# A gated cross-attention and mixture-of-experts block: one maximum over two banks, another ring of banks, another order of loads

## Chip, cores and metric

The kernel runs on all 8 cores of one Trainium2 chip, one batch element per core; no data passes between cores. The time is the device time of the slowest core, in microseconds. Before the change the median of three runs is 457.43 us (454.09 to 488.82).

## What is computed

Per core: x [512 x 256] and a context [512 x 256], in float32. Four blocks follow one another, each on a layer norm of the running x, each added to it with a gate tanh(g):

```
x = x + tanh(g_xattn[0]) * cross_attention(layernorm(x), ctx, mask)     # layer 0
x = x + tanh(g_ffn[0])   * transformer_block(layernorm(x))              # layer 1 + "swiglu"
x = x + tanh(g_xattn[1]) * cross_attention(layernorm(x), ctx)           # layer 2
x = x + tanh(g_ffn[1])   * gelu_experts_top2(layernorm(x))              # "lora"
```

The attentions have 16 heads of width 16 over 512 queries and 512 keys: softmax(q k / 4) v, then an output projection. Layer 0 masks keys. The transformer block holds RMS norm, self-attention (layer 1), RMS norm and 8 SwiGLU experts of width 512 with top-2 gates; all experts are computed for all tokens. The last block has 8 gelu experts of rank 64, top-2.

## The kernel before

**Precision.** Operands are split in a rounded high part and the low rest, and products are made of three passes (high x high, high x low, low x high), which brings back float32 accuracy.

**Attention.** The heads are taken in 8 pairs; the two heads of a pair are the two "sides" of a step. A step is one pair and one tile of 128 rows, so a layer has 32 steps. The scores are computed twice. `score` (L824; `score_alone`, L808, for the first pair or two of a layer, before the stacks have arrived) gives [128 queries x 512 keys] for each side, and VectorE takes the negated maximum of each side (L1339). After four steps POOL splits a pair's maxima in two parts (L576, L578), TensorE transposes them (task "N", L699), ScalarE or VectorE copies them out to `max_rows` (L1048), and a DMA of two issues (`load_max`, L450) puts them as two more rows under the query stack. `score_again` (L853), `LAG` = 8 steps behind, gives the scores transposed, [128 keys x 512 queries], the maximum subtracted by those rows; ScalarE takes exponentials to `probs` (L1130), and `weigh` (L896) multiplies by the values.

**Stacks.** For `score` and `score_again` the parts of a head's queries or keys must lie under each other on the partitions. 24 DMAs per layer (`start_stack`, L371) move them from `qk_part`; SyncE issues them (in layer 0 ScalarE issues the 3 of one side of the first keys). Rows for masks and maxima come from `fill_rows` by `set_rows` (L438).

**Banks.** PSUM has 8 banks. The first scores go round banks 0 to 3 for the first 12 maxima, then 0 to 2; a step waits for the maxima of the banks that it reuses (`wait_for_bank`). The second scores go round banks 3, 4 and 6 (from exponential 52 on 2, 4, 6 and 3). The weighing has bank 5. Projections of values, transposed maxima and the later transposes ("O", "OT") share bank 7.

**Order.** Each engine's program is written out by hand, step by step. In step i TensorE does `score(i)`, the transposed maxima if due (`N_AT`, steps 5, 9, 13, ...), clock-keeping matmuls if listed (`keep_clock`, L859: products of the identity that nobody reads), `score_again(i - 8)`, `weigh(i - 9)`, then value tiles, biases or the output's transposes. ScalarE in step i: the copy of transposed maxima, the exponentials of step i - 8, then copies of tasks. VectorE: the two maxima, then its tasks. SyncE: loads; `set_rows`; the layer's stack transfers; then `load_max` for pairs 0 to 7 in turn. Each engine's instructions and each queue's DMA issues go in program order, and waits are on semaphores.

**Start.** SyncE loads the first constants, mask, context, three weights of layer 0, the other constants and three output weights, without a wait; ScalarE loads x first. POOL makes `fill_rows` of the mask in five instructions (L521 to L528), then the low parts of the weights (L514), then clears `v_aug`. VectorE does the norm of x. Before its first tasks TensorE keeps its clock by `WARM_AT_FIRST`.

Of the kernel before, what the change touches and what calls it, by code (L numbers as in the profile page):

```python
# [11 lines left out]
F32 = mybir.dt.float32  # L12
# [4 lines left out]
ALU = mybir.AluOpType  # L17
# [3 lines left out]
P = 128  # L21
# [13 lines left out]
MASKED = -1e8 / SCALE  # L35
RSQRT_SEED, RSQRT_GAIN, RSQRT_OFFSET = 0x5F1FFFF9, 0.703952253, 2.38924456
# [8 lines left out]
SIDES = 2  # L45
# [17 lines left out]
V_AT = {0: (4, 5, 6, 7), 1: (3, 4, 6, 7)}  # L63
# [22 lines left out]
M_BACK = [min((b for b in range(1, u + 1) if M_BANK[u - b] == M_BANK[u]), default=None) for u in range(UNITS)]  # L86

WIDE_FROM = 52
E_BANK = [(3, 4, 6)[e % 3] if e < WIDE_FROM else (2, 4, 6, 3)[(e - WIDE_FROM) % 4] for e in range(UNITS)]
E_BACK = [min((b for b in range(1, e + 1) if E_BANK[e - b] == E_BANK[e]), default=None) for e in range(UNITS)]  # L90
# [7 lines left out]
WARM_CLOSING_BANK = 3  # L98
# [5 lines left out]
               ("wg", NC * E1), ("g", 4), ("bg", 1), ("iota", 8), ("pair_pick", max(DIRECT)), ("fill_pick", 3), ("fold", E0),  # L104
# [41 lines left out]
def shared_schedule():  # L146
# [14 lines left out]
    for layer in range(LAYERS):  # L161
# [12 lines left out]
        for i in sorted(at):  # L174
            at[i] = [(kind, k, X_BANK) for kind, k in at[i]]
# [26 lines left out]
def build(nc, ins, out_d):  # L202
# [143 lines left out]

    STACK_DMAS = SIDES * (len(Q_ORDER) + len(K_ORDER))


    STACKED_BY_ACT = [(0, 1)]  # L350

    def stack_sides(layer, op, c, by_act):

        if c == 0 and (layer, op) in STACKED_BY_ACT:
            return (1,) if by_act else (0,)
        return () if by_act else (0, 1)

    def start_stack(eng, layer, op, c, part, by_act):
# [8 lines left out]
        for r in range(len(order)):  # L367
            for side in stack_sides(layer, op, c, by_act):
                if order[r] == part:
# [3 lines left out]
                                  ).then_inc(stack_loaded[c], 16)  # L373

# [53 lines left out]
    def _(sp):  # L428
        def load_stack(layer, op, c):
            for part in range(2):  # L430
                start_stack(sp, layer, op, c, part, False)
# [10 lines left out]
        def load_max(layer, i):  # L442

# [4 lines left out]
            for side in range(SIDES):  # L448
                row = HALF * side + max_row(layer)
                sp.dma_start(q_stack[row:row + 2, i, :].rearrange("r (t q) -> r t q", t=NT).bitcast(F32),  # L450
                             max_rows[2 * NT * side:2 * NT * side + 2 * NT, :].bitcast(F32)).then_inc(max_loaded[i], 16)
# [12 lines left out]
        for kind in KINDS_W:  # L464
            start_weights(sp, 0, kind)
        sp.dma_start(consts[:, CONST_FIRST:], ins["consts"][:, CONST_FIRST:]).then_inc(rest_loaded, 16)
        for n in range(LAYERS):
            sp.dma_start(wo[:, n], ins["att_w"][n, 3]).then_inc(wo_loaded, 16)

        ones = slice(FILL_AT + 2, FILL_AT + 4)  # L470
        for layer in range(LAYERS):
            if layer == 0:

                sp.wait_ge(fill_made, 5)
# [18 lines left out]
            for i in range(PAIRS):  # L493
                load_max(layer, i)
# [15 lines left out]
    def _(pool):  # L510
# [6 lines left out]
        rows = slice(0, FILL_AT + 4)  # L517
        pick = const("fill_pick", rows)
        pool.wait_ge(mask_loaded, 16)
        pool.wait_ge(const_loaded, 16)  # L520
        pool.tensor_scalar(fill_f[rows, :], mask_b[rows, :], -MASKED, MASKED, ALU.mult, ALU.add).then_inc(fill_made, 1)  # L521
        pool.wait_ge(fill_made, 1)
        pool.tensor_copy(fill_rows[rows, :], fill_f[rows, :]).then_inc(fill_made, 1)
        pool.wait_ge(fill_made, 2)
# [119 lines left out]
    def _(pe):  # L644
# [132 lines left out]
        def wait_for_bank(layer, i):  # L777
# [752 lines left out]
```

## Time and profile before

| | |
|---|---|
| runs | 457.43 us median (454.09 to 488.82) |
| profiled execution | 459.96 us; span of its slowest core, 3, 458.2 us |
| spans of the cores | 433.4 to 458.2 us |
| TensorE busy (core 3) | 432.2 us, 94% |
| VectorE busy | 289.1 us, 63%, of it the maxima 123.3 us |
| ScalarE busy | 203.7 us, 44%, of it the exponentials 103.9 us |
| POOL busy | 129.9 us, 28% |
| mean granted TensorE clock | 0.911 on core 3, 0.976 on core 1 |

Stages of core 3: start and layer 0 to 107 us, layer 1 to 212, the SwiGLU experts to 355, layer 2 to 432, the last block to the end.

How to read it: PE is TensorE's matmuls, PEld its weight loads, DVE VectorE, ACT ScalarE, POOL GpSimd, SPq and ACTq the DMA issues of SyncE and ScalarE. L1339 is a line of the kernel. In a timeline a row is start, duration, engine, line, operation, output and input, count, and in brackets the idle time before it and what ended that. A float32 matmul appears as two instructions, one for each of its passes. In the window rows the busy time of each engine is followed by the granted clock (1.00 is full rate), the share of time that the DMA engines were busy, and GB/s. The chain of waits is followed back from the last instruction to what released each step.

### The profile page before, as it was taken

How to read it: one execution, taken by the hardware profiler on the slowest of the kernel's cores; microseconds unless marked ns; L12 is line 12 of the kernel's file. 1: busy time of each engine (PE TensorE's matmuls, PEld its weight loads, DVE VectorE, ACT ScalarE, POOL GpSimd, SP SyncE). 2: the span in 40 equal slices, each digit the busy share in tenths (PEclk: the TensorE clock that was granted, in tenths of full speed). 3: DMA queues.
4: the chain of work that ended last, by engine and by line, in shares of the span. 5: the costliest groups of instructions: out<-in, count | busy, mean ns of one | idle time of the engine just before them, and what ended most of it. 6: DMA issues, size and time to landing. Idle time of an engine off the chain costs nothing.

```text
span 458.2 us, 7282 instructions; the slowest of 8 cores (433.4 to 458.2 us)
## 1 busy us (share of the span) xinstructions
PE 432.2 (94%) x2744; PEld 284.4 (62%) x2744; DVE 289.1 (63%) x547; ACT 203.7 (44%) x381; POOL 129.9 (28%) x150
## 2 busy tenths in 40 slices
PE   5969999999979999999999999999999989999997
PEld 4645334348643333457788888888889754444876
DVE  5673568525755545525797777777776698882355
ACT  2311568852315545866552243233311408886342
POOL 4604314002101110033654554463431024200002
PEclk9975579999985555999999999999999999999999
DMA  8670100040641100018003033030024230000001
GB/s 218 164 197 5 48 25 4 3 142 3 160 118 47 26 1 2 3 65 347 1 3 121 18 139 137 0 139 2 8 85 118 60 105 4 3 2 2 1 1 46
DMA packets 11670, 29.47 MB, mean 64 GB/s; under 512 B 1748, under 2 KB 3924, under 8 KB 10612
## 3 DMA queue, kind: packets, MB, share of 16 engines
q1 hardware_dynamic: 9860, 24.95, 17.5%
q10 hardware_dynamic: 1776, 4.06, 3.0%
q8 instruction: 22, 0.36, 0.3%
q14 instruction: 12, 0.10, 0.1%
HBM read 18.52 MB, written 0.52 MB: 42 GB/s over the span
## 4 chain that ended last, share of the span: by engine, by line
PE 85%; DVE 5%; ACT 3%; DMA 2%; SPq 2%; issue 2%; POOL 0%; DVEq 0%; ACTq 0%
PE ps L916 19%; PE ps L896 14%; PE ps L933 10%; PE ps L853 9%; PE ps L824 8%; PE ps L859 5%; PE ps L676 4%; PE ps L688 2%; PE ps L808 2%; ACT probs L1130 2%; SPq L371 2%; PE ps L705 1%; PE ps L872 1%; DVE neg_max L1339 1%; PE ps L716 1%
## 5 line engine op out<-in xcount | busy, mean ns | idle before, releaser
L1339 DVE TENSOR_REDUCE neg_max<-ps 128x1 f32<-128x512 f32 x192 | 123.3, 686 | 56.6 <-PE ps L824 51.1
L1130 ACT ACTIVATE probs<-ps 128x512 f32<-128x512 f32 x192 | 103.9, 595 | 58.8 <-PE ps L853 58.8
L896 PE MATMUL ps<-probs,v_aug 128*32 128x256 f32 x768 | 71.0, 453 | 1.3 <-ACT probs L1130 1.3
L1164 ACT ACTIVATE o_t<-ps 128x512 f32<-128x512 f32 x32 | 19.1, 598 | 81.2 <-PE ps L916 81.2
L853 PE MATMUL ps<-stacks 50*128 50x512 f32 (+1 forms) x192 | 50.3, 524 | 3.7 <-ACT probs L1130 3.7
L824 PE MATMUL ps<-stacks 48*128 48x512 f32 (+1 forms) x152 | 46.0, 601 | 3.9 <-DMA stacks<-qk_part 3.3
L859 PE MATMUL ps<-consts 128*128 128x128 f32 x276 | 43.2, 299 | 6.6 <-DMA consts<-in_consts 3.6
L576 POOL CAST max_parts<-neg_max 128x8 fp32r<-128x8 f32 x24 | 4.6, 190 | 153.6 <-DVE neg_max L1339 153.6
L916 PE MATMUL ps<-x_part,stacks 128*128 128x512 f32 x192 | 46.6, 392 | 0.0
L916 PE MATMUL ps<-x_part,odd_space 128*128 128x512 f32 x192 | 46.5, 391 | 0.0
L859 PEld LDWEIGHTS ps<-consts 128*128 128x128 f32 x276 | 38.4, 208 | 11.4 <-DMA consts<-in_consts 3.6
L824 PEld LDWEIGHTS ps<-stacks 48*128 48x128 f32 (+1 forms) x152 | 17.5, 227 | 41.3 <-DVE neg_max L1339 29.8
L896 PEld LDWEIGHTS ps<-probs,v_aug 128*32 128x32 f32 x768 | 16.9, 116 | 37.3 <-issue 20.3
L916 PEld LDWEIGHTS ps<-x_part,stacks 128*128 128x128 f32 x192 | 35.1, 188 | 7.2 <-ACT x_part L1034 0.2
L916 PEld LDWEIGHTS ps<-x_part,odd_space 128*128 128x128 f32 x192 | 35.1, 188 | 6.7
L853 PEld LDWEIGHTS ps<-stacks 50*128 50x128 f32 (+1 forms) x192 | 21.6, 221 | 17.2 <-ACT probs L1130 9.3
L933 PEld LDWEIGHTS ps<-stacks,qk_part 128*128 128x128 f32 x192 | 25.0, 191 | 1.6 <-POOL qk_part L617 0.4
L933 PE MATMUL ps<-stacks,qk_part 128*128 128x256 f32 x192 | 25.6, 283 | 0.0
L933 PE MATMUL ps<-odd_space,odd_hid 128*128 128x256 f32 x128 | 25.1, 282 | 0.0
L933 PEld LDWEIGHTS ps<-odd_space,odd_hid 128*128 128x128 f32 x128 | 20.8, 191 | 0.5
L808 PE MATMUL ps<-qk_part,odd_space 64*128 64x512 f32 x120 | 19.3, 426 | 1.2 <-DVE neg_max L1339 0.8
L1270 DVE RECIPROCAL rec<-ps 128x16 f32<-128x16 f32 x12 | 3.1, 258 | 26.6 <-PE ps L705 26.6
(174 smaller groups left out, 593.6 us busy)
## 6 DMA issues: line engine op xcount, KB each, us to landing
stacks<-qk_part SPq DMA_DIRECT2D x69, 128.0 KB, 2.9
probs<-in_exp_w SPq DMA_DIRECT2D x5, 1536.0 KB, 6.9
raw<-in_exp_w SPq DMA_DIRECT2D x2, 1536.0 KB, 7.5
w_raw<-in_att_w ACTq DMA_DIRECT2D x6, 256.0 KB, 2.7
raw<-in_exp_w ACTq DMA_DIRECT2D x1, 1536.0 KB, 8.0
raw<-in_lora_w SPq DMA_DIRECT2D x2, 512.0 KB, 3.9
w_raw<-in_att_w SPq DMA_DIRECT2D x3, 256.0 KB, 8.4
wo<-in_att_w SPq DMA_DIRECT2D x3, 256.0 KB, 9.1
```

The source lines that it names most:

```text
L371: eng.dma_start(dst[row:row + SHARED_ROW - 2:3, CP * c:CP * c + CP, :].bitcast(F32), qk_part[HALF * side:HALF * side + HALF, op, part, c, ...
L676: last = pe.matmul(out, w_part[wp][:, m, c, tile(i)], data[ap][:, c, :], start=(n, c) == (0, 0), stop=(n, c) == (K_PIECES - 1, NC - 1))
L808: last = pe.matmul(banks[side], q_alone[at, pair, qp, t * P:t * P + P], qk_part[at, 1, kp, 0, :], start=n == 0 and not MASKED_LAYER[layer] ...
L824: pe.matmul(ps[:, M_BANK[SIDES * i + side], :], q_stack[at, pair, t * P:t * P + P], k_stack[at, pair, :], start=True, stop=True).then_inc( ...
L853: pe.matmul(ps[:, E_BANK[SIDES * i + side], :], k_stack[at, pair, kt * P:kt * P + P], q_stack[at, pair, :], start=True, stop=True).then_in ...
L859: pe.matmul(ps[:, bank, 0:P], ident, ident, start=True, stop=True)
L896: last = pe.matmul(ps[at:at + VW, PV_BANK, cols], v_aug[:, kt, SIDES * pair + side, :], probs[:, (NT * pair + kt) % PROBS, side, QH * half ...
L916: last = pe.matmul(dst[:, f % 2, :], part(e, wp, which)[:, c * FF + f * P:c * FF + f * P + P], x_part[ap][:, c, :], start=k == 0, stop=k == 5)
L933: last = pe.matmul(ps_y[:, t % 2, 0:D], hid_part[e % 2][ap][:, f, t * P:t * P + P], part(e, wp, 2)[:, f * D:f * D + D], start=k == 0, stop ...
L1130: act.activation(probs[:, slot, side, :], ps[:, E_BANK[SIDES * e + side], :], ACT.Exp, scale=SCALE).then_inc(exped, 1)
L1164: act.activation(silu[:, f % 2, :], ps_g[:, f % 2, :], ACT.Silu).then_inc(silu_made, 1)
L1339: dve.tensor_reduce(neg_max[:, pair % 2, side, t:t + 1], ps[:, M_BANK[SIDES * i + side], :], AX.X, ALU.max, negate=True).then_inc(maxed, 1)
```

## The change

- **Maxima.** One `tensor_reduce` reads both sides' banks, [128 x 2 x 512], and counts 2. The first scores use four banks, two neighbours for a step, in all 32 steps; a step waits for the maxima two steps back.
- **Banks.** Exponentials share the ring of banks 4, 5 and 6 with the transposed maxima of pairs 1 to 7, in the order of their use (`exp_ring`); from exponential 52 on the ring is 2, 6, 4, 5. Each user waits for its predecessor in its bank. Weighing moves to bank 7, "O" and "OT" to bank 3, where the first "O" waits for all maxima of the layer.
- **Pair 0's maxima** go to the query stack by two DMA issues of ScalarE, right after its copy; SyncE does pairs 1 to 7.
- **Stacks of layer 0.** ScalarE issues the four transfers of the first queries' high part after taking those queries, and none of the keys.
- **Loads.** ScalarE issues x, then the key and query weights. SyncE issues constants, mask and context, waits for the context, and then issues the value weights, the other constants and the output weights.
- **Fill rows** are one VectorE instruction ahead of the norm (with new constants `fill_levels`); POOL's five are gone, and POOL clears `v_aug` first.
- **Weights.** Keys' and queries' high parts are made after the context's high parts, the values' after the first transposes of x; the first pass of a projection waits for the high weights alone.
- **Value tiles** of layer 0 one step earlier each.
- **Clock keeping** at the start 7, 4, 1 in place of 9, 3, 2; three in place of two before a layer's first second scores; two in place of one in steps 5 to 7 of layer 2.

```diff
-V_AT = {0: (4, 5, 6, 7), 1: (3, 4, 6, 7)}
+V_AT = {0: (3, 4, 5, 6), 1: (3, 4, 6, 7)}
-PV_BANK = 5
+PV_BANK = 7
+O_BANK = 3
+SPARE_BANK = 5
 X_BANK = 7
-FOUR_UNTIL = 12
-M_BANK = [(0, 1, 2, 3)[u % 4] if u < FOUR_UNTIL else (0, 1, 2)[u % 3] for u in range(UNITS)]
...
+M_BANK = [u % 4 for u in range(UNITS)]
...
+def exp_ring():
+    users, banks = [], {}
+    for i in range(SCORE_STEPS):
+        if i + LAG in N_AT:
+            users.append(("N", N_AT.index(i + LAG)))
+        users += [("E", SIDES * i), ("E", SIDES * i + 1)]
+    wide = users.index(("E", WIDE_FROM))
+    for k, user in enumerate(users):
+        banks[user] = (4, 5, 6)[k % 3] if k < wide else WIDE_BANKS[(k - wide) % 4]
...
-WARM_AT_FIRST = {"C": 9, "T": 3, "K": 2}
+WARM_AT_FIRST = {"C": 7, "T": 4, "K": 1}
-WARM_STEPS = ({}, {1: 1, 2: 1, 5: 1}, {i: 1 for i in range(LAG)})
+WARM_STEPS = ({}, {1: 1, 2: 1, 5: 1}, {i: 1 + (i > 4) for i in range(LAG)})
...
# SyncE
+                sp.wait_ge(ctx_loaded, 16)
+                start_weights(sp, 0, "V")
+                sp.dma_start(consts[:, CONST_FIRST:], ins["consts"][:, CONST_FIRST:]).then_inc(rest_loaded, 16)
+                for n in range(LAYERS):
+                    sp.dma_start(wo[:, n], ins["att_w"][n, 3]).then_inc(wo_loaded, 16)
+                sp.wait_ge(fill_made, 1)
-                sp.wait_ge(fill_made, 5)
...
-            for i in range(PAIRS):
+            for i in range(1, PAIRS):
                 load_max(layer, i)
...
# TensorE
                     if i == 0 and (wp, ap) == (0, 0):
                         pe.wait_ge(x_act, x_act_of(source))
+                        pe.wait_ge(w_high, 3 * stage + m + 1)
+                    if i == 0 and (wp, ap) == (1, 0):
                         pe.wait_ge(w_low, 3 * stage + m + 1)
...
         def wait_for_bank(layer, i):
-            backs = [u + 1 - M_BACK[u] for u in (SIDES * i, SIDES * i + 1) if M_BACK[u]]
-            if backs:
-                pe.wait_ge(maxed, UNITS * layer + max(backs))
+            if i >= 2:
+                pe.wait_ge(maxed, UNITS * layer + SIDES * (i - 1))
...
+            for side in range(SIDES):
+                wait_for_ring(layer, ("E", SIDES * i + side))
             if i + LAG in NO_WEIGHING:
-                keep_clock(2, E_BANK[SIDES * i])
+                keep_clock(3 if i == 0 else 2, E_BANK[SIDES * i])
...
# ScalarE
                 act.dma_start(x_res[:, :, :], tiles_of(ins["x"])).then_inc(x_loaded, 16)
+                for kind in KINDS_W[:2]:
+                    start_weights(act, 0, kind)
...
                     take(layer, "N", N_AT.index(i))
+                    if i == N_AT[0]:
+                        act.wait_ge(x_act, x_act_of((layer, "N", 0)))
+                        start_max(act, layer, 0)
...
# VectorE
+                dve.tensor_scalar(fill_rows[rows, :], mask_b[rows, :], levels[:, 0:1], levels[:, 1:2],
+                                  ALU.mult, ALU.add).then_inc(fill_made, 1)
                 norm(0, x_res, lambda t: dve.wait_ge(x_loaded, 16))
...
-                    for side in range(SIDES):
-                        n = UNITS * layer + SIDES * i + side
-                        dve.wait_ge(scored, n + 1)
-                        dve.tensor_reduce(neg_max[:, pair % 2, side, t:t + 1],
-                                          ps[:, M_BANK[SIDES * i + side], :], AX.X, ALU.max,
-                                          negate=True).then_inc(maxed, 1)
+                    dve.wait_ge(scored, UNITS * layer + SIDES * (i + 1))
+                    bank = M_BANK[SIDES * i]
+                    dve.tensor_reduce(neg_max[:, pair % 2, :, t], ps[:, bank:bank + SIDES, :], AX.X, ALU.max,
+                                      negate=True).then_inc(maxed, SIDES)
```

## Rows read from the trace of the kernel before

**Rows 1.** Spans and mean granted clocks of the cores.
```profile
core 1: 433.4 us, clock 0.976
...
core 3: 458.2 us, clock 0.911
```

**Rows 2.** Windows of core 3: length, busy us (PE, PEld, DVE, ACT, POOL), clock, DMA.
```profile
28.40:62.50 34.10, 32.27 (x135) 15.63 (x135) 16.23 (x26) 11.36 (x25) 9.16 (x14) 0.50 0.18 54
...
134.20:182.00 47.80, 46.19 (x239) 17.13 (x239) 23.45 (x37) 22.79 (x45) 7.04 (x14) 0.50 0.07 18
182.00:214.90 32.90, 31.35 (x248) 18.27 (x246) 14.98 (x43) 22.88 (x43) 8.30 (x10) 1.00 0.33 127
363.80:430.00 66.20, 62.84 (x504) 30.54 (x504) 45.94 (x77) 41.27 (x81) 12.16 (x21) 1.00 0.09 26
```

**Rows 3.** Window of core 1 in layer 1, same columns.
```profile
125.80:132.60 6.80, 6.56 (x31) 2.70 (x31) 2.58 (x4) 3.13 (x7) 0.00 (x0) 0.50 0.15 40
```

**Rows 4.** Chain of waits of core 3, layer 1: start, us, what.
```profile
132.67 0.66 SPq L450
...
133.37 1.75 DMA stacks<-gates_t
```

**Rows 5.** Timeline of core 3 around that wait: start, us, instruction.
```profile
115.98 16.64 SPq L371 DMA_DIRECT2D stacks<-qk_part  x24
...
127.93 0.27 ACT L1048 ACTIVATE gates_t<-ps 16x128 fp32r<-16x128 f32 x1 [0.72 <-PE ps L699]
...
135.16 1.22 PE L859 MATMUL ps<-consts 128*128 128x128 f32 x4 [2.97 <-DMA stacks<-gates_t]
```

**Rows 6.** The same wait on core 5, then on core 6, from their TensorE timelines.
```profile
121.84 1.08 PE L859 MATMUL ps<-consts 128*128 128x128 f32 x4 [2.46 <-DMA stacks<-gates_t]
...
127.09 1.23 PE L859 MATMUL ps<-consts 128*128 128x128 f32 x4 [3.39 <-DMA stacks<-gates_t]
```

**Rows 7.** Window of core 7 over layer 1's loop.
```profile
118.00:190.00 72.00, 67.37 (x524) 34.85 (x522) 45.08 (x87) 45.62 (x90) 16.12 (x28) 0.95 0.25 81
```

**Rows 8.** Timeline of core 3, full-rate steps of layer 2.
```profile
385.32 6.62 DVE L1339 TENSOR_REDUCE neg_max<-ps 128x1 f32<-128x512 f32 x10 [0.36 <-PE ps L824]
...
386.09 0.50 PE L824 MATMUL ps<-stacks 48*128 48x512 f32 x2
...
386.43 0.39 PE L853 MATMUL ps<-stacks 50*128 50x512 f32 x2
...
386.76 0.64 PE L896 MATMUL ps<-probs,v_aug 128*32 128x256 f32 x8
...
390.47 1.09 ACT L1130 ACTIVATE probs<-ps 128x512 f32<-128x512 f32 x2 [0.20 <-PE ps L853]
...
391.12 0.50 PE L853 MATMUL ps<-stacks 50*128 50x512 f32 x2 [0.51 <-ACT probs L1130]
...
391.72 1.08 ACT L1130 ACTIVATE probs<-ps 128x512 f32<-128x512 f32 x2 [0.16 <-PE ps L853]
```

**Rows 9.** DMA issues of ScalarE's queue: size each, median us to landing.
```profile
stacks<-qk_part ACTq DMA_DIRECT2D x3, 128.0 KB, 4.2
```

**Rows 10.** Groups of instructions of core 3, whole run: count, busy us, mean ns.
```profile
L859 PE MATMUL ps<-consts 128*128 128x128 f32 x276 | 43.2, 299 | 6.6 <-DMA consts<-in_consts 3.6 <-DMA stacks<-gates_t 3.0
...
L1272 DVE TENSOR_TENSOR x_norm<-ps,rec 128x256 f32<-128x256 f32 x12 | 5.1, 424 | 0.4
...
L1245 DVE TENSOR_TENSOR x_part<-ps,x_part 128x512 fp32r<-128x512 f32 x6 | 3.9, 687 | 2.3 <-ACT x_part L1032 2.2
```

**Rows 11.** Timeline of core 3, the start.
```profile
9.10 0.16 DVE L128 SCALAR_TENSOR_TENSOR small<-small 128x4 f32<-128x4 f32 x1
...
9.29 1.22 DVE L130 SCALAR_TENSOR_TENSOR small<-small 128x4 f32<-128x4 f32 x1
...
10.52 6.19 SPq L438 DMA_DIRECT2D stacks<-fill_rows  x4
...
28.93 0.80 PE L824 MATMUL ps<-stacks 50*128 50x512 f32 x2 [3.34 <-DMA stacks<-qk_part]
```

More of the change, by code:

```diff
@@ L81 @@
 EXPERT_AT = 36
-PV_BANK = 5
+PV_BANK = 7
+O_BANK = 3
+SPARE_BANK = 5
 X_BANK = 7
-FOUR_UNTIL = 12
-M_BANK = [(0, 1, 2, 3)[u % 4] if u < FOUR_UNTIL else (0, 1, 2)[u % 3] for u in range(UNITS)]
-M_BACK = [min((b for b in range(1, u + 1) if M_BANK[u - b] == M_BANK[u]), default=None) for u in range(UNITS)]
+M_BANK = [u % 4 for u in range(UNITS)]
 WIDE_FROM = 52
-E_BANK = [(3, 4, 6)[e % 3] if e < WIDE_FROM else (2, 4, 6, 3)[(e - WIDE_FROM) % 4] for e in range(UNITS)]
-E_BACK = [min((b for b in range(1, e + 1) if E_BANK[e - b] == E_BANK[e]), default=None) for e in range(UNITS)]
+WIDE_BANKS = (2, 6, 4, 5)
+def exp_ring():
[7 more added lines that the diff above has]
+        banks[user] = (4, 5, 6)[k % 3] if k < wide else WIDE_BANKS[(k - wide) % 4]
+    last = {}
+    before = {}
+    for user in users:
+        before[user] = last.get(banks[user])
+        last[banks[user]] = user
+    return banks, before
+RING_BANK, RING_BEFORE = exp_ring()
+E_BANK = [RING_BANK["E", u] for u in range(UNITS)]
 WARM = (18, 0, 18)
@@ L174, in shared_schedule @@
         for i in sorted(at):
-            at[i] = [(kind, k, X_BANK) for kind, k in at[i]]
+            at[i] = [(kind, k, O_BANK if kind in ("O", "OT") else RING_BANK.get((kind, k), X_BANK)) for kind, k in at[i]]
         if layer == 1:
@@ L345, in build, with start_stack @@
         "l_high l_low h_made gelu_made s_made gated l_hid_high l_low_pool l_low_dve ly_made out_made gate_w_set")
+    STACKED_BY_ACT = (0, 0, 0, 0)
     STACK_DMAS = SIDES * (len(Q_ORDER) + len(K_ORDER))
[L350 to L358, printed above, removed]
+    def start_stack(eng, layer, op, c, part):
         dst, order = ((q_stack, Q_ORDER), (k_stack, K_ORDER))[op]
@@ L373, in start_stack, with start_max @@
                                   ).then_inc(stack_loaded[c], 16)
+    def start_max(eng, layer, i):
+        for side in range(SIDES):
+            row = HALF * side + max_row(layer)
+            eng.dma_start(q_stack[row:row + 2, i, :].rearrange("r (t q) -> r t q", t=NT).bitcast(F32),
+                          max_rows[2 * NT * side:2 * NT * side + 2 * NT, :].bitcast(F32)).then_inc(max_loaded[i], 16)
     def start_weights(eng, layer, kind):
@@ L430, in load_stack @@
             for part in range(2):
-                start_stack(sp, layer, op, c, part, False)
+                if (layer, op, c, part) != STACKED_BY_ACT:
+                    start_stack(sp, layer, op, c, part)
         def set_rows(stack, row, source):
@@ L447, in load_max @@
                 sp.wait_ge(x_act, x_act_of((layer, "N", i)))
-            for side in range(SIDES):
-                row = HALF * side + max_row(layer)
-                sp.dma_start(q_stack[row:row + 2, i, :].rearrange("r (t q) -> r t q", t=NT).bitcast(F32),
-                             max_rows[2 * NT * side:2 * NT * side + 2 * NT, :].bitcast(F32)).then_inc(max_loaded[i], 16)
+            start_max(sp, layer, i)
         def load_expert(e):
@@ L839, in score_again @@
                     pe.wait_ge(rows_loaded, 16 * (4 + 2 * layer))
[L840 to L847 removed]
+            for side in range(SIDES):
+                wait_for_ring(layer, ("E", SIDES * i + side))
             if i + LAG in NO_WEIGHING:
[L849 removed]
+                keep_clock(3 if i == 0 else 2, E_BANK[SIDES * i])
             rows = max_row(layer) + 2
@@ L854, in score_again, with keep_clock @@
                           start=True, stop=True).then_inc(kq_scored, 1)
-        def keep_clock(matmuls, bank=PV_BANK):
+        def keep_clock(matmuls, bank=SPARE_BANK):
             for _ in range(matmuls):
```

94 lines of the change are left out of this document (42 added, 52 removed).

## The prediction

> **What bounds the kernel now.** I read the spans and clocks of the cores first. Eight cores run the same program on data of the same shape, yet the fastest, core 1, takes 433.4 us and the slowest, core 3, 458.2 [rows 1]; the time is the slowest's. A granted clock of 1.00 is 2.4 GHz and 0.50 is 1.2 GHz, so a core's time at half rate is twice its span times what its clock lacks of 1: 2 x 458.2 x 0.089 = 81.6 us on core 3, 20.8 on core 1. The two then give (458.2 - 433.4) / (81.6 - 20.8) = **0.408 us of span per us at half rate**. At half rate a matmul takes twice as long, so up to 0.5 would be lost, and the waits that remain make it less: the spread between cores is clock.
>
> The windows say where core 3 lost it: 34.1 us in layer 0 and 47.8 us in layer 1, and nothing in layer 2; core 1 has 6.8 us in layer 1 [rows 3]. Then I looked for what TensorE did just before its clock fell. In layer 1 the chain of waits runs through SyncE: the rows of the first pair's maxima are issued at 132.67, the second half at 133.37 and landed 1.75 us later [rows 4]. The timeline around it shows that ScalarE had those rows ready at 127.93 + 0.27 = 128.20, but SyncE was busy issuing 24 stack transfers from 115.98 to 132.62, and `load_max` stands behind them in its queue. TensorE finished its last score at 132.19 and sat idle 2.97 us; its clock, 1.00 until then, was 0.50 from 134.2 [rows 2, 5]. All eight cores have this wait, from 2.46 us (core 5) to 3.39 us (core 6) [rows 6], and none keeps its clock in this layer: core 7, one of the least hit, has a mean of 0.95 from 118 to 190 us [rows 7], which is 7 us at half rate. Layer 2 has the same loop without this wait (its stack transfers are issued earlier) and stays at 1.00.
>
> At full rate a step of the attention loop has three nearly equal bounds [rows 8]. VectorE: ten maxima take 6.62 us, a new one every 0.66, so 1.32 us for two. TensorE: 0.34 from one group's start to the next, 0.33, then the weighing's 0.64, which overlaps a little: about 1.25. The loop between ScalarE and TensorE over the ring of three banks: exponentials start at 390.47 and, with TensorE waiting for nothing but them (its wait of 0.51), again at 391.72: 1.25. At half rate TensorE alone bounds: 239 passes fill 46.19 of 47.8 us [rows 2].
>
> **The change, part by part.** The sum is made on core 3's execution, 459.96 us (span 458.2 and 1.8 around it); that is 2.5 above the median of the runs.
>
> *The first maxima's rows are issued by ScalarE.* They are ready at 128.20. Two issues of 0.66 each: the second starts at about 128.95. Between issue and landing the nearest rows are 1.75 us (the same transfer on an almost idle queue, [rows 4]) and 4.2 us (stack transfers from ScalarE's queue beside SyncE's stream, [rows 9]); so it lands between 130.7 and 133.2, where TensorE arrives at 132.2. Small transfer, busy engines: I take the middle, a rest of 0.3 us, so **-2.7** (bounds -3.0 and -2.0). What ScalarE has behind it, the value tiles of steps 6 and 7, waits up to 1.3 us and is not ready before 129.9 anyway. Next in line for layer 1 are pair 1's rows on SyncE, wanted four steps later, by when SyncE's stream has ended: nothing.
>
> On this hangs the larger term. Without the pause, layer 1 should keep its clock as layer 2 does: 47.8 x 0.408 = **-19.5** (bound on the other side: 0, the clock falls anyway). Every core gains at least its 6.8.
>
> The Trainium skill (DMA: Bandwidth & Descriptors, "Queues, rings and completion order") says that each engine takes the queues it has work for in turn, a packet at a time. By that the rows from ScalarE's queue pass between stack packets rather than behind the stream, which would put the landing at the early end and the term at -3.0; the rows here hold no small transfer in such company.
>
> *One maximum over two banks.* Reads of PSUM by VectorE cost 0.687 us for 512 elements and 0.424 for 256 [rows 10], 1.03 ns per element, so 1024 elements cost 0.687 + 0.526 = 1.21, in place of twice 0.687. VectorE's part of a step falls from 1.32 to about 1.18. But TensorE and the exponentials' loop stand at 1.25, so at most 0.05 to 0.07 of it shows, and not in steps with a transpose, a skipped or a doubled weighing, where TensorE is behind. Of core 3's 96 steps some 14 are at half rate and gain nothing once layer 1 is cured; of the other 82 half gain 0.05: **-2.0** (bounds: 0; and 82 x 0.13 = -10.7 if VectorE were the only bound). The maxima's ring of four banks for all steps lets TensorE score a step further ahead, which is inside this.
>
> *Transposed maxima in the exponentials' ring.* 21 times a step's second score must wait for both exponentials of the step before, and the next step for the 0.27 us copy. ScalarE and TensorE run in step, so those exponentials are over when TensorE gets there; at worst one exponential, 0.54 us, is waited for. 21 x 0.05 = **+1.0** (bounds 0 and +11). Bank 7 for the weighing and bank 3 for the later transposes: their banks are free long before, nothing.
>
> *Extra clock-keeping matmuls.* Three more in layer 2's steps 5 to 7, two passes each at 0.299 [rows 10], one more before each layer's second scores. VectorE's wait covers most: **+0.4** (bounds 0 and +1.8).
>
> *The start.* The fill rows become one VectorE instruction of about 0.6 us ahead of the norm, and it also waits for the mask. POOL's five go, and with them stalls such as VectorE's 1.22 us for a [128 x 4] operation, where the same kind takes 0.16 undisturbed [rows 11]. The key and query weights go to ScalarE's queue behind x, the context sees less traffic, the first key pass waits for the high weights alone. Projections start 1 to 2 us earlier. But step 4 waits for stacks on SyncE's queue (3.34 us idle until 28.93 [rows 11]). SyncE now waits for the context, issues five loads and then the four row transfers that took 6.19 us and ended at 16.71; with one stack issue fewer before it, I put the stacks' landing 0.5 us earlier: **-0.5** (bounds -3 and +1.5). TensorE comes to that wait sooner and waits longer, so layer 0's clock still falls. I leave its 34.1 us, as eight cores draw the slowest again; with 6.8 and 47.8 us, layer 1's extremes, it would be -11 or +6.
>
> Sum: 459.96 - 2.7 - 19.5 - 2.0 + 1.0 + 0.4 - 0.5 = 436.7. A little off for the median below this execution: **436 us**.
>
> **Rivals.** *The clock of layer 1 falls anyway.* The rows land at 133.2 or later, or smaller pauses (ring, first steps) do it too. For it: it falls on all eight cores now. Against: layer 2 has pauses of up to 0.51 us and no fall [rows 2, 8]. Then the 19.5 comes back in part or whole, 439 to 456, around 452 on the slowest of eight. The Trainium skill (TensorE: Matmul & The Clock Gate, "A second HAM failure mode: psum-queue depth-cycling") names cycling through PSUM banks with short pauses as enough to lower the clock; layer 2, which cycles so, speaks against it here.
>
> *The half rate does not end: slower.* In its half-rate stretch TensorE is paced by its own work. If the new waits for both exponentials keep pauses in it, so that the clock doesn't return within layer 1, the 33 us that layer 1 now runs at full rate (182.0 to 214.9) become 33 / (1 - 0.408) = 55.7: 459.96 + 22.7 - 3.7 = 479. It decides from 3.7 / 0.408 = 9 us more at half rate than now. It needs the first rival's cause as well.
>
> *Layer 0 keeps its clock too.* If the stacks land early enough to leave a pause of under 1 us: 436.7 - 34.1 x 0.408 = 423. The issue times of SyncE speak against it.
>
> *The change doesn't move the wait* (the transfer's latency was the wait, not the queue): the 4.5 us between ready and issue exclude it, so it has no case of its own.
>
> **How the numbers follow.** Forecast 0.64, with a range of its own of 429 to 443 (the draw of layer 0 and the unknown costs); clock falls anyway 0.20; half rate stays 0.08; layer 0 cured too 0.08. About 2% (448.3 and 466.6) is what a measurement of this kernel can tell from no change. Faster: 0.64 + 0.08 + the lower quarter of the first rival = 0.76 or so; I say 0.74; within 2% 0.18; slower 0.08. The range 425 to 455 takes in the forecast, most of the first rival and a part of the third.
>
> **What would show it.** Right: SyncE no longer ahead of the first maxima's rows, TensorE's wait at layer 1's first second-score under 1 us, granted clock 1.00 from there to the layer's end on all cores; merged maximum of 1.2 us; full-rate steps at 1.25; layer 0 still with 7 to 48 us at half rate, setting which core is last. Wrong: half rate in layer 1 after a short wait; steps of over 1.32 at full rate; a wait in layer 0 so long or short that its clock differs.

## The result: 442 us, and the profile after

The changed kernel takes **441.98 us** (median of 4 runs, 441.03 to 460.17), the kernel before 458.14 (4 runs) on the same chip. The ratio is **0.967**, with an interval of 0.958 to 0.976; in some executions the cores of one or both dies run longer at a lower clock (the one at 460.17 here), and ratios leave these executions out while medians have them all. The profiled execution took 441.31. The forecast was 436, with 429 to 443 as its own range: right in direction and in its main mechanism, 6 us too low, because three terms of its sum were wrong.

The spans of the cores after, which lay between 433.4 and 458.2 before [rows 1]:

```profile
core 0: 435.5 us, clock 0.988
...
core 2: 439.5 us, clock 0.983
core 3: 439.5 us, clock 0.971
```

The windows of core 3 (us from the span's start; busy time and instructions of PE, PEld, DVE, ACT and POOL; granted clock; DMA share; GB/s), to be held against [rows 2]:

```profile
31.60:52.00 20.40, 18.99 (x74) 9.85 (x72) 8.59 (x8) 6.08 (x15) 6.51 (x8) 0.50 0.20 51
128.20:178.20 50.00, 46.23 (x394) 20.16 (x393) 32.26 (x31) 36.73 (x72) 8.21 (x20) 1.00 0.09 24
354.00:403.00 49.00, 45.06 (x389) 19.59 (x387) 32.12 (x31) 35.54 (x70) 9.43 (x18) 1.00 0.01 3
```

Layer 1 runs at 1.00 from its first step to its last; the same holds on all eight cores, whose clocks stay at 1.00 from 42 to 52 us to the end of the work. Layer 0 still falls, for 10.2 to 20.5 us (6.8 to 34.1 before). The timeline of core 3 shows what became of the wait in layer 1 (start, duration, instruction, and in brackets the idle time before it):

```profile
124.44 0.27 ACT L1064 ACTIVATE gates_t<-ps 16x128 fp32r<-16x128 f32 x1 [0.72 <-PE ps L709]
...
124.74 1.30 ACTq L393 DMA_DIRECT2D stacks<-gates_t  x2
...
128.18 0.49 PE L847 MATMUL ps<-stacks 48*128 48x512 f32 x2
...
128.60 0.74 PEld L875 LDWEIGHTS ps<-consts 128*128 128x128 f32 x6 [0.24 <-DMA stacks<-gates_t]
128.60 0.94 PE L875 MATMUL ps<-consts 128*128 128x128 f32 x6
129.46 0.50 PE L869 MATMUL ps<-stacks 50*128 50x512 f32 x2
...
131.29 0.50 PE L869 MATMUL ps<-stacks 50*128 50x512 f32 x2 [0.88 <-ACT probs L1148]
```

The rows are ready at 124.71 and ScalarE issues them at 124.74; in [rows 5] they were ready at 128.20 and went out at 132.67 behind SyncE's 24 stack transfers. TensorE's matmuls go from score to identity products to second score (L869) without a pause; a weight load waits 0.24 us for the rows. The pause of 0.88 us before the next second score is new: every core has one at this place in layers 1 and 2, and the clock stays at 1.00 through all sixteen.

**Where the time went, stage by stage.** From the timelines, the median of the eight cores in us. A "loop" is the stretch from the first to the 32nd second score of a layer; all kernels below are in it, so that the experiments can refer to it. The half-rate column gives the range over the cores.

| kernel | first score that needs stacks | from it to the first second score, layer 0 | loop 0 | the same wait in layer 1 | loop 1 | first eight steps of layer 2 | loop 2 | half rate in layer 0; in layer 1 |
|---|---|---|---|---|---|---|---|---|
| before | 30.1 | 14.6 | 46.2 | 4.5 | 53.9 | 12.1 | 46.3 | 7-34; 7-48 |
| after | 31.8 | 13.9 | 48.1 | 1.3 | 48.8 | 11.6 | 48.7 | 10-20; 0 |
| e1: after, rows by SyncE | 31.8 | 14.1 | 48.1 | 5.2 | 56.0 | 11.6 | 48.4 | 14-31; 10-51 |
| e2: before, rows by ScalarE | 30.0 | 15.0 | 46.2 | 1.1 | 46.5 | 12.0 | 46.3 | 10-24; 0 |
| e3: before, filler in the wait | 30.1 | 16.0 | 47.5 | 3.9 | 46.9 | 12.1 | 46.3 | 10-34; 0-44 |
| e4: after, two maxima | 32.0 | 13.4 | 48.0 | 1.3 | 48.8 | 11.8 | 48.7 | 7-14; 0 |
| e5: after, loads as before | 29.2 | 13.9 | 48.0 | 1.3 | 48.5 | 11.6 | 48.4 | 7-31; 0 |
| e6: e2 with the ring | 29.7 | 14.4 | 51.9 | 1.1 | 49.7 | 12.0 | 50.9 | 7-41; 0-27 |
| e7: e2 with fillers | 29.5 | 12.1 | 46.2 | 1.1 | 46.5 | 12.0 | 46.3 | 0-27; 0 |
| e8: after, own bank | 31.9 | 13.4 | 45.8 | 1.3 | 46.3 | 11.6 | 46.3 | 7-14; 0 |
| e9: e8 with e5 | 28.4 | 13.5 | 45.8 | 1.3 | 46.0 | 11.6 | 46.0 | 3-34; 0 |
| e10: e9 with fillers | 30.2 | 10.6 | 45.8 | 1.3 | 46.0 | 11.6 | 46.0 | 0; 0 |
| e11: e10, two maxima | 30.5 | 10.6 | 45.8 | 1.3 | 46.0 | 11.8 | 46.0 | 0; 0 |
| e12: after, once more | 32.6 | 13.9 | 48.0 | 1.3 | 48.8 | 11.6 | 48.7 | 7-14; 0 |

The experts (139.2) and the stages between (19.7, 13.7, 14.9, 9.7, 32.0) are the same in before and after. On core 3 the account in the order of the columns is +0.9, -2.8, -1.6, -3.3, -15.0, -0.4 and +2.4, with +0.2 for the wait between the last two, and 19.5 in all by the last matmul (455.2 to 435.7); core 3 of before was the core with the most half rate. So the wait and the clock of layer 1 gave some 18 to 20 us, and **every loop at full rate became 2.4 us longer** (46.3 to 48.7), which nothing in the forecast had. The merged maximum itself is as short as forecast; two rows of the page of before, then the same two of after (count, busy us, mean ns, idle before and its releaser):

```profile
L1339 DVE TENSOR_REDUCE neg_max<-ps 128x1 f32<-128x512 f32 x192 | 123.3, 686 | 56.6 <-PE ps L824 51.1
...
L824 PEld LDWEIGHTS ps<-stacks 48*128 48x128 f32 (+1 forms) x152 | 17.5, 227 | 41.3 <-DVE neg_max L1339 29.8
```

```profile
L1362 DVE TENSOR_REDUCE neg_max<-ps 128x2 f32<-128x1024 f32 x96 | 117.4, 1225 | 41.3 <-PE ps L847 32.2
...
L847 PEld LDWEIGHTS ps<-stacks 48*128 48x128 f32 (+1 forms) x152 | 14.6, 189 | 31.9 <-issue 25.2
```

1225 ns for 1024 elements in place of 2 x 686, and of the 41.3 us that the score's weight load stood idle before, VectorE released 29.8; now, of 31.9, "issue", that is nothing visible, leads with 25.2. That VectorE was relieved and the loop grew is the question of the experiments.

### The profile page after: what moved, and what is told of

It reads as the page before. It is cut to its first block, busy times and chain, and to the rows that moved or that the text cites. A ratio compares the mean times of both kernels' runs of the same rounds, so it can differ in the third digit from the quotient of the medians.

```text
span 439.5 us, 7360 instructions; the slowest of 8 cores (435.5 to 439.5 us)
## 1 busy us (share of the span) xinstructions
PE 408.2 (93%) x2752; PEld 280.4 (64%) x2752; DVE 281.7 (64%) x452; ACT 203.7 (46%) x381; POOL 125.5 (29%) x145
## 4 chain that ended last, share of the span: by engine, by line
PE 84%; ACT 4%; DMA 4%; DVE 3%; issue 2%; SPq 2%; DVEq 0%; ACTq 0%
PE ps L932 20%; PE ps L912 11%; PE ps L949 10%; PE ps L869 8%; PE ps L847 7%; PE ps L875 7%; ACT probs L1148 3%; PE ps L684 3%; PE ps L831 3%; PE ps L696 3%; DMA h_res<-in_ctx 2%; SPq L386 2%; DMA stacks<-qk_part 2%; PE ps L717 1%; PE ps L668 1%
## 5 line engine op out<-in xcount | busy, mean ns | idle before, releaser
L1362 DVE TENSOR_REDUCE neg_max<-ps 128x2 f32<-128x1024 f32 x96 | 117.4, 1225 | 41.3 <-PE ps L847 32.2
L912 PE MATMUL ps<-probs,v_aug 128*32 128x256 f32 x768 | 60.1, 390 | 1.3 <-ACT probs L1148 1.3
L869 PE MATMUL ps<-stacks 50*128 50x512 f32 (+1 forms) x192 | 45.2, 464 | 8.1 <-ACT probs L1148 7.3
L875 PE MATMUL ps<-consts 128*128 128x128 f32 x284 | 43.0, 293 | 5.8 <-DMA consts<-in_consts 3.9
L932 PE MATMUL ps<-x_part,odd_space 128*128 128x512 f32 x192 | 46.5, 391 | 0.0
L875 PEld LDWEIGHTS ps<-consts 128*128 128x128 f32 x284 | 38.1, 202 | 11.4 <-DMA consts<-in_consts 3.9
L847 PE MATMUL ps<-stacks 48*128 48x512 f32 (+1 forms) x152 | 38.2, 499 | 5.0 <-DMA stacks<-qk_part 5.0
L847 PEld LDWEIGHTS ps<-stacks 48*128 48x128 f32 (+1 forms) x152 | 14.6, 189 | 31.9 <-issue 25.2
L869 PEld LDWEIGHTS ps<-stacks 50*128 50x128 f32 (+1 forms) x192 | 19.4, 183 | 23.2 <-issue 10.0
L912 PEld LDWEIGHTS ps<-probs,v_aug 128*32 128x32 f32 x768 | 15.7, 108 | 27.5 <-ACT probs L1148 16.6
```

The costliest lines, as they stand in the source:

```text
L847: pe.matmul(ps[:, M_BANK[SIDES * i + side], :], q_stack[at, pair, t * P:t * P + P], k_stack[at, pair, :], start=True, stop=True).then_inc( ...
L869: pe.matmul(ps[:, E_BANK[SIDES * i + side], :], k_stack[at, pair, kt * P:kt * P + P], q_stack[at, pair, :], start=True, stop=True).then_in ...
L875: pe.matmul(ps[:, bank, 0:P], ident, ident, start=True, stop=True)
L912: last = pe.matmul(ps[at:at + VW, PV_BANK, cols], v_aug[:, kt, SIDES * pair + side, :], probs[:, (NT * pair + kt) % PROBS, side, QH * half ...
L932: last = pe.matmul(dst[:, f % 2, :], part(e, wp, which)[:, c * FF + f * P:c * FF + f * P + P], x_part[ap][:, c, :], start=k == 0, stop=k == 5)
L1362: dve.tensor_reduce(neg_max[:, pair % 2, :, t], ps[:, bank:bank + SIDES, :], AX.X, ALU.max, negate=True).then_inc(maxed, SIDES)
```

## Experiments

**Theories.** A: layer 1's gain is the issue by ScalarE alone, through the clock; the merged maximum brings nothing, and the ring costs the 2.4 us of each loop. Rival B: the merged maximum and the ring of four banks carry part of the gain. For the lost 2.4 us: A1, the ring as such (the transposed maxima take one turn in it every four steps); A2, only that a step's first score waits for both banks. For the clock: C1, the pause makes it fall; C2, the mix of work in the loop does.

**e1, undone in the changed kernel.**

```
-            for i in range(1, PAIRS):
+            for i in range(PAIRS):
                 load_max(layer, i)
...
-                    if i == N_AT[0]:
-                        act.wait_ge(x_act, x_act_of((layer, "N", 0)))
-                        start_max(act, layer, 0)
```

> The changed kernel, with the rows of the first pair's maxima issued by SyncE again, behind the 24 stack transfers. Theory (the queue makes the wait, the wait makes the clock fall): TensorE waits 2.5 to 3.5 us again ahead of layer 1's first second-score on every core, every core falls to 1.2 GHz there for 7 to 48 us, and the slowest core ends 3 + 7 to 19 us later, 450 to 462 us. Rival (the new ring and the other loads changed the clock): no fall in layer 1, only about 3 us more, 445 us.

463.38 us in the profiled execution and 467.38 in the next (all four: 463.38 to 491.03), against 449.72 to 453.55 of the kernel before on the same chip. Two rows of core 4's timeline and one of its windows:

```profile
130.98 1.37 SPq L393 DMA_DIRECT2D stacks<-gates_t  x2
133.52 1.34 PEld L875 LDWEIGHTS ps<-consts 128*128 128x128 f32 x6 [3.44 <-DMA stacks<-gates_t]
```

```profile
132.00:184.00 52.00, 49.07 (x257) 18.55 (x261) 23.70 (x20) 23.92 (x48) 7.45 (x16) 0.52 0.06 17
```

The wait is back and so is the half rate, on all eight cores. Without the issue by ScalarE the rest of the change is slower than the kernel before.

**e2, that part alone in the kernel before**: the same `start_max` and the same two edits, nothing else.

> The kernel before, with only the rows of the first pair's maxima issued by ScalarE. Theory: the wait in layer 1 is under 0.5 us, the granted clock stays 1.00 there on all cores, and the full-rate loop keeps the 46.3 us per layer of before, so it is faster than the changed kernel as well: 432 to 440 us. Rival: the gain came from the parts together, and this alone gives less than half of it, over 448 us.

437.27 us (5 runs), ratio 0.967 [0.959, 0.976]; the profiled execution 435.02, 6.3 below that of the whole change. Layer 1 is at 1.00 on all cores, loops 46.2 to 46.5. One window, of core 3:

```profile
122.00:170.00 48.00, 45.98 (x393) 20.39 (x392) 34.73 (x57) 35.82 (x71) 8.23 (x20) 1.00 0.12 34
```

The ratio is that of the whole change, to its own measurements of the kernel before, so the difference between the two rests on the spans: 428.6 to 433.2 here, 435.5 to 439.5 in after, and 435.7 to 440.5 on this same chip in e4, which is after with two maxima. **B falls: one part gives all the gain, and the other parts together cost some 6 us.**

**e3, the pause made shorter, not removed** (kernel before):

```
+            if layer == 1 and i == 0:
+                keep_clock(FILLER)          # FILLER = 6
```

> The kernel before, with six identity products of TensorE (twelve passes, about 2.6 us at full rate) in the wait of layer 1; the rows still land late. Theory (the pause makes the clock fall, not the late rows): clock 1.00 through layer 1 on most or all cores, the wait's 3 us stays, so 3 us behind the kernel in which ScalarE issues the rows: 435 to 444 us. Rival (the clock falls for another reason, such as the mix of work in the loop): half rate in layer 1 as before, 454 to 460 us.

451.17 us (10 runs), ratio 0.996 [0.989, 1.004]. The wait that was left on cores 1, 4 and 2, and their windows 134 to 182 us:

```profile
129.59 0.71 PE L862 MATMUL ps<-consts 128*128 128x128 f32 x4 [0.95 <-DMA stacks<-gates_t]
...
134.79 0.71 PE L862 MATMUL ps<-consts 128*128 128x128 f32 x4 [1.73 <-DMA stacks<-gates_t]
...
126.64 0.71 PE L862 MATMUL ps<-consts 128*128 128x128 f32 x4 [1.30 <-DMA stacks<-gates_t]
```

```profile
134.00:182.00 48.00, 46.21 (x396) 20.89 (x395) 31.05 (x53) 37.40 (x72) 10.67 (x21) 1.00 0.08 24
...
134.00:182.00 48.00, 45.10 (x381) 19.05 (x385) 31.66 (x52) 35.37 (x69) 7.84 (x18) 0.96 0.06 19
...
134.00:182.00 48.00, 47.12 (x288) 17.58 (x280) 26.57 (x42) 26.79 (x53) 7.84 (x18) 0.60 0.05 13
```

Four cores kept their clock (0.95, 0.97, 1.12, 1.26), four lost it (0.93, 1.30, 1.60, 1.73) for 3.4 to 44.4 us. The work is the same on all of them, so the mix of work alone (C2) does not decide, and the wait of 2.46 to 3.39 us, after which all eight fell, is what changed: C1. Around 1 us it is a draw. With eight cores, of which the slowest counts, half of them saved gave no gain that the measurement can tell. Two cores also fell in layer 2's first steps, for 3.4 and 23.9 us, which no core did in the profile of before.

**e4, two maxima again in the changed kernel**: the loop over sides with two `tensor_reduce` of 512.

> The changed kernel, with the two sides' maxima taken by two VectorE instructions again; banks, ring and loads as changed. Theory (at full rate the loop of TensorE, ScalarE and the weighing takes 1.30 to 1.31 us a step, so VectorE's part of 1.18 or 1.32 hardly shows): 0 to 2 us slower, at most 0.02 us a step where VectorE's 1.32 passes 1.31. Rival (VectorE was the bound and the merged maximum paid for the ring): 0.1 us a step and more, 8 us or more slower.

The profiled execution took 442.28 against 441.31. All loops are equal (48.0, 48.8, 48.7), and on core 1 in layer 2 each interval between exponentials is, to 0.01 us. Only layer 2's first eight steps, where the maxima have no exponentials beside them, differ: 11.8 against 11.6. That is all that the merged maximum brings.

**e5, the order of the first loads as before** (all weights on SyncE's queue, no wait for the context ahead of them).

> The changed kernel, with the loads in the order of before: SyncE issues key, query and value weights, the other constants and the output weights without waiting for the context, ScalarE loads x alone. Theory (the new order makes mask, context and the stack transfers later): mask and context land 1 to 3 us earlier, TensorE's first score over a stack starts at 28 to 30 us in place of 30 to 33, and the time falls by 1 to 3 us, to 439 to 441. Rival (the later first score comes from the fill rows on VectorE or the longer wait for stacks): no change beyond 0.5 us, or slower.

Seven cores have spans of 432.0 to 435.2 (after: 435.5 to 439.5); the eighth drew 30.7 us at half rate in layer 0, took 442.9 and set the time (444.69 profiled, 443.55 in the next; after had 441.03 to 442.65). So spans fell by some 3 us and the time did not. The first score that needs stacks starts at 29.2, not 31.8. Two pieces of core 2's chain in after, and the first of them in e5:

```profile
1.64 9.19 DMA h_res<-in_ctx
...
26.18 6.73 DMA stacks<-qk_part
```

```profile
1.64 7.06 DMA h_res<-in_ctx
```

The same transfer, issued at the same time, takes 2 us longer where ScalarE's queue carries two weight matrices beside it. One pair of cores is not enough for a size (x itself took 7.1 and 4.3 us on them). Over the five profiles with the loads of after the first transpose of the context starts at 10.4 to 10.9 (median of cores), over the nine with those of before at 9.4 to 10.5, on average 0.8 earlier.

What the time did not gain lies in layer 0's clock. A core's whole time at half rate is twice its span times what its clock lacks of 1: in the executions that the ratios take, it was over 30 us on none of 64 cores of after, e4, e8 and e12 (at most 28.2), and on 6 of 64 of e2, e5 and e9 (30.4 to 38.4), which have the loads of before. In e1, with the loads of after, one core had 30.7 in layer 0, so the new order does not exclude it; whether it makes the long falls rarer, and by what, no run shows.

**e6, the ring alone**: e2 with the transposed maxima in the exponentials' banks (3, 4, 6) and the joint wait.

```
-            if backs:
-                pe.wait_ge(exped, UNITS * layer + max(backs))
+            for side in range(SIDES):
+                wait_for_ring(layer, ("E", SIDES * i + side))
```

> The kernel before with two parts of the change: ScalarE issues the first rows, and the transposed maxima of pairs 1 to 7 share the ring of three banks (3, 4, 6) with the exponentials, each user waiting for its predecessor. Two maxima, other banks, loads and clock keeping as before. Theory (the ring costs the full-rate loop 2.5 us a layer): first to 32nd exponential of a layer 48.7 us in place of 46.2, so 6 to 8 us over the kernel without the ring: 442 to 446. Rival (the ring costs what the prediction had, 1 us in all, and the rest comes from banks or order): 436 to 439.

458.07 us (11 runs), ratio 1.006 [0.998, 1.014], where e2 had 0.967. Up to the last six steps of a layer the intervals are those of after (on core 1 in layer 2, us: e2 1.24 1.30 ... 2.20 ... 1.88; e6 and after 1.80 1.31 ... 2.44 ... 2.43), but for one of 1.60 in after that e6, with 1.30, has not. **So the ring with its joint wait, not the merged maximum, is what the loops lost.** The last steps are a fault of this experiment, not of the change: my order of the four wide banks gives unit 53 the bank of unit 51. It shows something of its own, though, in core 2's timeline and the window behind it:

```profile
401.61 1.09 ACT L1169 ACTIVATE probs<-ps 128x512 f32<-128x512 f32 x2 [0.86 <-PE ps L889]
402.83 0.50 PE L889 MATMUL ps<-stacks 50*128 50x512 f32 x2 [1.32 <-ACT probs L1169]
```

```profile
403.60:407.00 3.40, 3.40 (x26) 1.45 (x22) 0.68 (x2) 1.11 (x3) 0.00 (x0) 0.50 0.00 0
```

A pause of 1.32 us after one of 0.51 in the loop, and seven of eight cores fell there in layer 2. The same two pauses end the loops of layers 0 and 1, where five and three of eight fell: 15 of 24 in all. Without them this work stays at 1.00 (layer 2 of e2). One core (6) also fell in layer 1 after the pause of 0.88 us, which the seven others and all those of after, e4, e5 and e12 came through.

**e7, e2 with identity products in layer 0's pauses**: four ahead of the first score, eight ahead of the first that needs stacks.

> The kernel before with ScalarE issuing the first rows, and in layer 0 four identity products ahead of the first score and eight (16 passes, 3.4 us at full rate) ahead of the first score over a stack. Theory (the pause there makes layer 0's clock fall): half rate in layer 0 falls from 10 to 24 us to under 7 on most cores, 3 to 6 us faster: 430 to 434. Rival (the clock falls there in any case, by the gaps between value tiles and biases): half rate as before and 0 to 2 us slower.

438.33 us (4 runs, lowest 431.43), ratio 0.958 [0.928, 0.988]. Four cores kept their clock from 14 us on; the others fell at 35 to 37 us, for 3.4, 3.4, 6.8 and 27.3. By then the wait for the stacks was over; pauses between value tiles lie there, which no filler covered (0.94 and 0.47 us on core 2). The longest was 0.80 to 1.05 us on the cores that fell and 0.84 to 0.95 on those that did not: a draw again.

**e8, the ring with separate waits** (changed kernel):

```
-            for side in range(SIDES):
-                wait_for_ring(layer, ("E", SIDES * i + side))
+            wait_for_ring(layer, ("E", SIDES * i))
             if i + LAG in NO_WEIGHING:
                 keep_clock(3 if i == 0 else 2, E_BANK[SIDES * i])
...
             for side in range(SIDES):
+                if side:
+                    wait_for_ring(layer, ("E", SIDES * i + side))
```

> The changed kernel, in which each of a step's two second scores waits for the user of its own bank alone, where both waits stood ahead of both matmuls. Theory (both exponentials of the step before are waited for once a transposed maximum is in the ring): in the steps without weighing the interval between exponentials falls from 2.44 to 2.2 us and after a transpose from 1.31 to 1.25; 1 to 4 us faster, 438 to 441. Rival (the loop over weighing and exponentials sets the pace, the ring's wait only where it blocks the identity products): under 0.5 us.

The loops are 45.8, 46.3, 46.3: all 2.4 us are back, and spans are 427.2 to 432.6 (profiled execution 434.42 against 441.31). The pause of 0.88 us is gone as well. **A2, not A1.** The kernel before waited for both banks in front of both scores, too, but without transposed maxima in the ring the later of the two was the first exponential of the step before. What the wait does is to be seen where a step has no weighing. Core 1 of the changed kernel in layer 2:

```profile
366.36 1.08 ACT L1148 ACTIVATE probs<-ps 128x512 f32<-128x512 f32 x2 [0.22 <-PE ps L869]
...
367.23 0.28 PE L709 MATMUL ps<-consts,max_parts 128*16 128x128 f32 x1
...
367.56 0.52 PEld L875 LDWEIGHTS ps<-consts 128*128 128x128 f32 x4 [0.24 <-ACT probs L1148]
367.59 0.68 PE L875 MATMUL ps<-consts 128*128 128x128 f32 x4
...
368.20 0.50 PE L869 MATMUL ps<-stacks 50*128 50x512 f32 x2
...
368.80 1.08 ACT L1148 ACTIVATE probs<-ps 128x512 f32<-128x512 f32 x2 [0.51 <-PE ps L869]
```

and the same kind of step on core 1 of e8:

```profile
360.93 1.09 ACT L1149 ACTIVATE probs<-ps 128x512 f32<-128x512 f32 x2 [0.21 <-PE ps L870]
...
361.77 0.28 PE L709 MATMUL ps<-consts,max_parts 128*16 128x128 f32 x1
...
361.89 0.61 PE L876 MATMUL ps<-consts 128*128 128x128 f32 x4
...
362.43 0.50 PE L870 MATMUL ps<-stacks 50*128 50x512 f32 x2
...
363.02 1.58 ACT L1149 ACTIVATE probs<-ps 128x512 f32<-128x512 f32 x3 [0.19 <-PE ps L870]
```

In after the two exponentials end at 367.44. The transpose moved the ring on by one, so the second side's bank is the one that the second exponential reads; the identity products (L875) and both scores stand behind its end, start at 367.59 and 368.20, and the next exponentials come 2.44 us after the last. In e8 the products start before that exponential ends (361.89 against 362.02), and the next ones come after 2.09.

**e9 to e12, together on one chip**: e8 with e5; that with identity products (4, 12, and 1, 3, 2 in the steps 5 to 7); the latter with two maxima; the changed kernel once more.

> The changed kernel with two edits together: each second score waits for its own bank alone, and the loads of the start in the order of the kernel before. By the theory that the ring's joint wait costs 2.5 us in each layer (48.8 against 46.3) and the order of the loads 3.5 us at the start, the spans come to about 438 - 7.5 - 3.5 = 427 us on most cores and the time to about 430, the two gains adding up as they lie in different stretches. Rival: both shift the same wait for the stacks in layer 0, so that they don't add up: 431 to 434. Layer 0 still falls to half rate for 7 to 20 us on each core in both, layers 1 and 2 keep their clock.

> The same with identity products in layer 0's pauses: four ahead of the first score, twelve ahead of the first score that needs the stacks, and one, three and two in the steps 5, 6 and 7. By the theory that a pause of TensorE is what makes the clock fall, layer 0 keeps its clock on most cores: 7 to 20 us at half rate times 0.41 is 3 to 8 us less than without them, spans of 421 to 424 and a time near 425. Rival: the clock falls in layer 0 for another reason (the first stretch of work is too thin, whatever fills the pauses), then the time is that of the kernel without them or up to 1 us above.

> The last one with two maximum instructions for each step in place of one. By the theory that the loop of exponentials and TensorE sets the step and VectorE is off the path, the intervals of the loop stay within 0.02 us and the time within 1 us of the same kernel with one maximum. Rival: with the joint wait gone, VectorE's two maxima (1.37 us a step) are what a step of 1.24 to 1.31 waits for: 0.06 us in some 60 steps, 3 to 4 us more.

> The changed kernel unaltered, beside the three others on the same chip, so that they are compared with it directly: 441 us by its four earlier runs, 0.967 of the kernel before. By both theories the kernel with both edits is 11 us below it, and with the identity products 14 to 19.

The kernel before had 455.55 us (7 runs) on this chip. e12's profiled execution took 441.87. e9: 437.5 in the profiled execution (432.20 to 446.16 over 4), six cores between 423.7 and 426.7 and two, with 20.5 and 34.1 us at half rate in layer 0, at 431.3 and 435.7. The gains of e5 and e8 do add up (first score with stacks at 28.4, loops 45.8 to 46.0), but the slowest core is the one with the worst draw. **e10: 428.57 us, ratio 0.939 [0.926, 0.953]** (428.21, 428.52 and 428.63, and one of 443.61, in which core 5 had a clock of 0.946); spans:

```profile
core 2: 423.5 us, clock 0.996
core 3: 426.4 us, clock 1.000
...
core 6: 425.7 us, clock 1.000
```

and, of core 2's timeline, the filler that fills the wait for the stacks with nothing idle behind it, then a window of core 3 over layer 0's first steps:

```profile
25.97 2.84 PE L881 MATMUL ps<-consts 128*128 128x128 f32 x24
28.74 0.50 PE L852 MATMUL ps<-stacks 50*128 50x512 f32 x2
```

```profile
16.40:42.00 25.60, 24.84 (x149) 18.15 (x147) 15.71 (x17) 6.30 (x13) 5.38 (x12) 1.00 0.70 127
```

No core of the profiled execution falls in any layer. e11, with two maxima: 429.31 us, 0.940 [0.933, 0.948]; the loops are the same to 0.1 us, so even with the joint wait gone the merged maximum is off the path there, and only layer 2's first eight steps show 0.2 us. e10 is faster than both the kernel before and the changed one.

## Why the prediction was right, and where it was not

- **First maxima's rows by ScalarE, -2.7: right.** Core 3 4.6 to 1.3 us, -3.3; no pause of the matmuls is left on any core. I had allowed a rest of 0.3 for a landing among SyncE's stream. By the trace's semaphore updates the rows landed 2.3 to 3.0 us after the second issue began (between the bounds of 1.75 and 4.2), on core 3 after 3.0, some 0.25 us before its last score ended. The rule from the Trainium skill that I weighed there (DMA: Bandwidth & Descriptors, "Queues, rings and completion order") put the term at -3.0 by a landing at the early end; the term came so, the landing did not.
- **Layer 1's clock, -19.5: the mechanism right, the size 2 too large.** Core 3's loop went from 63.7 to 48.8; against the 46.3 of a loop at full rate, 47.8 us at half rate had cost 17.4, which is 0.36 us per us and not the 0.408 drawn from two whole spans. e1 and e2 show it from both sides.
- **Merged maximum, -2.0: wrong.** Its duration was right (1.225 against 1.21), the path was not. I put VectorE, TensorE and the exponentials' loop all near 1.25 and let 0.05 us per step show. e4 and e11 show zero in the loops and 0.2 us in all. Two maxima fit beside the loop of exponentials, scores and weighing, whose ordinary steps take 1.24 to 1.31 in either kernel.
- **Ring, +1.0 of bounds 0 and +11: the term that was mis-sized.** It measured 2.3 + 2.5 + 2.4 = 7.2 (loops of after less those of e8, which keeps the ring). I had named the wait for both exponentials and then argued that they are over when TensorE gets there. That holds in most of the 21 steps (0.00 to 0.07 us more) and not where the step has no weighing: about +0.55 in the first and the last of a layer's four such steps and +0.24 in the two others, as there the identity products, too, stand behind the wait. Of layer 2's 2.4 another 0.3 is the one interval of 1.60, which e5 and e6 lack; its cause is open.
- **Clock-keeping, +0.4: not seen**, 11.6 against 12.1 in the steps concerned, of which e4 gives 0.2 to the maximum.
- **The start, -0.5: wrong in sign.** The first score with stacks comes 1.7 us later (31.8 against 30.1). With the loads as before it comes 0.9 earlier (e5), so the order of the loads costs 2.6 (4.2 between e9 and e12) and the rest gains. "The context sees less traffic" was the step that failed: weights on ScalarE's queue run beside the context. About 0.8 us is seen in the context; the rest may be the constants and `wo` weights that now stand ahead of the stacks in SyncE's queue, which no run separated. The same section of the Trainium skill says that an engine serves its queues in turn, which for this transfer speaks against the change; on core 2 it took 9.19 us against 7.06, so there the trace agrees, and I should have priced the start by it.
- **Layer 0 left as it is: right that it falls, with a gain that the sum did not have.** 10 to 20 us at half rate instead of 7 to 34; core 3 got 4.4 us from that (-2.8 and -1.6), which hides part of the loops' loss. In the forecast this is luck; that it comes in part from the new order of loads is possible (e5) and not shown.
- The first rival (clock falls anyway) and the second (half rate stays) did not happen in layer 1, although after has new pauses of 0.88 us there; e1 shows the fall with the rows on SyncE: 463 and 467.

What stays open is why the half rate lasted 6.8 us on one core and 47.8 on another in the same loop.

## What to carry to other kernels

A single small transfer behind a long queue of issues can cost more than anything else in the change, if the pause it makes lowers TensorE's clock: look up what ran just before each fall. When a resource joins a ring, wait for each member where it is used, not for all in front of the first. And where the slowest of eight cores sets the time, a cure that works on some of them may gain nothing: four of eight kept their clock in e3, and the ratio was 0.996; in e9 six cores stood at 424 to 427 and two set 437.5, and with no core falling in layer 0 (e10) the profiled execution took 428.21.

## What the runs showed of the hardware

- After a pause of 0.88 us in layers 1 and 2 the clock stayed at 1.00 in 64 of 64 cases (after, e4, e5, e12; e6 in layer 1: 7 of 8). Of five cores with 0.93 to 1.26 us one fell (e3). Of three with 1.30 to 1.73 us all fell (e3), yet after e6's pauses of 0.51 and 1.32 us only 15 of 24. After 2.46 to 3.39 us all eight fell (before, [rows 6]), and all eight of e1 after 2.51 to 3.27. No sharp limit shows. The Trainium skill (TensorE: Matmul & The Clock Gate, "HAM oscillation — how this bites in real kernels") describes waits for a DMA that bring the half rate; by that, layer 1 of the kernel before and of e1 agrees.
- Once low, the clock came back after anything from 3.4 to 51.2 us (e3, e1), with TensorE busy for 49.07 of 52.00 us in the longest case.
- A VectorE maximum over 1024 elements of two PSUM banks took 1225 ns, over 512 of one 686: 1.05 ns per element more, close to the 1.03 between 256 and 512 elements in other operations [rows 10].
